# First half's router: silu, logits and the rounds of top-8 in other slots of the steps

**Profile.** How to read it: one execution, slowest core, us unless ns; L and a number is a source line. 1 busy time by engine, 2 the same in 40 slices (tenths; PEclk the granted TensorE clock), 3 DMA queues, 4 the chain that set the end, 5 groups by cost and what they waited for, 6 DMA issues and landing times.

```text
span 1070.3 us, 21269 instructions
## 1 busy us (share of the span) xinstructions
PE 991.9 (93%) x6436; PEld 845.4 (79%) x6436; DVE 729.6 (68%) x2168; ACT 591.3 (55%) x1234; POOL 672.7 (63%) x784
## 2 busy tenths in 40 slices
PE   4799999999989998879999999999999999999990
PEld 3578778777877877658898888888888888888880
DVE  4678888888877798757554787565556756765633
ACT  1155565556565555456656555555555556555642
POOL 5556666666666565267757665776666767666543
PEclk8899999999999999899999999999999999999995
DMA  6344344433333332525676666666676666666636
GB/s 191 84 103 98 100 106 103 103 99 102 102 101 97 85 81 70 182 94 168 156 223 124 160 141 168 136 158 152 160 218 158 141 155 149 147 155 143 184 54 176
DMA packets 114918, 142.56 MB, mean 133 GB/s; under 512 B 15104, under 2 KB 88064, under 8 KB 114688
## 3 DMA queue, kind: packets, MB, share of 16 engines
q1 hardware_dynamic: 86432, 105.56, 34.2%
q0 software_dynamic: 24576, 33.57, 18.1%
q10 hardware_dynamic: 3808, 2.22, 0.7%
HBM read 90.70 MB, written 29.36 MB: 112 GB/s over the span
## 4 chain that ended last, share of the span: by engine, by line
PE 52%; ACT 1%; DMA 1%; POOL 1%; issue 1%; DVE 0%; ACTq 0%; POOLq 0%; SPq 0%
PE gate_bank L1349 16%; PE attn L1349 16%; PE value_bank L1349 16%; PE turn_bank L1359 2%; DMA last<-acc_rows 0%; ACT last L1590 0%; DMA acc_rows<-y,slots_now 0%; PE attn L1432 0%; PE attn L1406 0%; POOL acc_rows L1294 0%; DVE stats L1627 0%; DVE hidden L1620 0%; ACTq L1594 0%; ACT w_hi L1482 0%; POOL rstd L167 0%
## 5 line engine op out<-in xcount | busy, mean ns | idle before, releaser
L1294 POOL DMA_INDIRECT acc_rows<-y,slots_now x128 | 205.6, 1607 | 137.4 <-issue 73.4
L787 ACT ACTIVATE probsT<-scoreT 128x356 f32<-128x356 f32 x256 | 117.7, 468 | 137.6 <-PE scoreT L618 113.3
L945 DVE CUSTOM_DVE_ANT_0 scored<-score,band 128x178 f32<-128x178 f32 x512 | 149.9, 337 | 63.3 <-PE score L589 59.4
L1620 DVE TENSOR_TENSOR hidden<-gate,value_bank 128x512 f32<-128x512 f32 x128 | 87.9, 687 | 152.7 <-ACT gate L1495 152.6
L1495 ACT ACTIVATE gate<-gate_bank 128x512 f32<-128x512 f32 x128 | 76.6, 598 | 188.3 <-PE value_bank L1349 188.3
L1349 PE MATMUL attn<-w_hi,h_hi 128*128 128x256 f32 x512 | 146.1, 285 | 0.2
L1349 PE MATMUL attn<-w_hi,h_lo 128*128 128x256 f32 x512 | 143.3, 280 | 0.0
L1349 PE MATMUL attn<-w_lo,h_hi 128*128 128x256 f32 x512 | 143.3, 280 | 0.0
L589 PE MATMUL score<-k_stack,q_stack 96*128 96x178 f32 x512 | 123.8, 325 | 7.2 <-DVE nmax L945 4.2
L589 PEld LDWEIGHTS score<-k_stack,q_stack 96*128 96x128 f32 x512 | 88.9, 194 | 37.1 <-DVE nmax L945 17.3
L618 PE MATMUL scoreT<-q_stack,k_stack 97*128 97x356 f32 x256 | 116.5, 456 | 0.0
(11 more groups left out here) (214 smaller groups left out, 2374.9 us busy)
## 6 DMA issues: line engine op xcount, KB each, us to landing
arena<-in_w SPq DMA_DIRECT2D x96, 512.0 KB, 4.0
k_stack<-high_k SPq DMA_DIRECT2D x128, 64.0 KB, 2.2
q_stack<-high_q SPq DMA_DIRECT2D x128, 64.0 KB, 2.3
arena<-in_xT SPq DMA_DIRECT2D x16, 256.0 KB, 2.9
arena<-in_x SPq DMA_DIRECT2D x16, 256.0 KB, 3.1
arena<-in_cT SPq DMA_DIRECT2D x16, 256.0 KB, 3.7
k_stack<-low_k SPq DMA_DIRECT2D x64, 64.0 KB, 2.3
q_stack<-low_q SPq DMA_DIRECT2D x64, 64.0 KB, 2.2
```

Source lines behind the costliest of these rows:

```text
L787: nc.scalar.activation(probsT[g % 2][:, u % HG, :, :].rearrange("p a s -> p (a s)"), scoreT[u % 2][:, 0:2 * SPAN], ACT.Exp, scale=1.0 / DH ...
L945: op = nc.vector.tensor_tensor_reduce(scored[t % 2][:, q, :], score[t % 2][:, q * SPAN:(q + 1) * SPAN], band[:, q, :], -1.0, BIG, ALU.add, ...
L1294: nc.gpsimd.indirect_dma_start(dram["acc"][c], bass.IndirectOffsetOnAxis(ap=now[:, m:m + 1], axis=0), y[m][:], None, compute_op=ALU.add).t ...
L1620: nc.vector.tensor_tensor(hidden[f % 2][:], gate[f % 2][:], value_bank[f % 2][:], ALU.mult).then_inc(hidden_ready, 1)
```

**Starting point.**

| what | before |
|---|---|
| time, median of 3 runs (lowest to highest) | 1070.06 us (1069.51 to 1073.17) |
| the profiled execution: its time, its span | 1072.09 us, 1070.3 us |
| busy in the span: TensorE, VectorE, ScalarE, GpSimd | 93%, 68%, 55%, 63% |
| step 9 (no router work), from one copy of x1T in slot 1 on ScalarE (271.88) to the next (297.83) | 25.95 us |
| step 10 (silu), 297.83 to 326.23 | 28.40 us |
| step 11 (logits), 326.23 to 356.23 | 30.00 us |
| step 12 (softmax, two rounds), 356.23 to 383.72 | 27.49 us |
| step 13 (two rounds), 383.72 to 410.62 | 26.90 us |
| TensorE busy in 271.9 to 297.8 | 25.04 of 25.90 us |

**Computes.**

```python
x = layernorm(x + mix(x))                  # u = x @ B.T, scan over tokens with A, h @ W.T + b
x = layernorm(x + attention(x, ctx))       # 16 heads, rotary, |i-j| <= 50, softmax
router_logits = silu(x @ router_w1) @ router_w2                       # 256 -> 128 -> 16
expert_probs = softmax(router_logits.transpose(0, 2, 1), axis=-1)     # over tokens
expert_weights, token_indices = top_k(expert_probs, 64)
expert_weights = expert_weights / (expert_weights.sum(-1, keepdims=True) + 1e-09)
gate  = silu(einsum('becd,edf->becf', gathered, w1))
value = einsum('becd,edf->becf', gathered, w2)
x = layernorm(x + scatter_add(einsum('becf,efd->becd', gate * value, w3) * expert_weights))
```

**Modification.** The silu moves from slot 9 to slot 2 of step 10. The eight matmuls of the logits move from step 11, slot 13, to step 10, slot 9; there the bank was last used by O and not by V, so they wait for O to be read, and the V projection two slots later waits for the copy of the logits (before, the R projection did). The copy and the maximum go from step 11, slot 14, to step 10, slot 10, the exponential and the scaling from step 12 to step 11. The eight rounds go to slots 15 and 1 of steps 11 to 15.

```diff
@@ -704,10 +704,10 @@
                     if t == slot(it)["OX"] and there(it, "OX"):
                         pe.wait_ge(x2_ready, it.lin(1, -1))
                         transposed(it, "OX", x2cur)
-                    if only(it, 11, t, 13):
+                    if only(it, 10, t, 9):
                         pe.wait_ge(rw2_set, 1)
                         pe.wait_ge(silu_done, 1)
-                        pe.wait_ge(freed["V"], uses(it, "V"))
+                        pe.wait_ge(freed["O"], uses(it, "O"))
                         for c in range(GB):
                             mm = nc.tensor.matmul(bank("R")[:, 0:S], rw2_placed[:, c, :], r1[:, c * S:(c + 1) * S],
                                                   start=(c == 0), stop=(c == GB - 1))
@@ -728,10 +728,10 @@
                             mm.then_inc(keep["rows_turned"], 1)
                     if t == 11 and there(it, "V"):
                         first_use(it, "V", "wv")
+                        if it.fixed and it.i == 10:
+                            pe.wait_ge(logits_kept, 1)
                         project(it, "V", wv, cT[(it.r + 1) % 2], turned_x=True)
                     if t == slot(it)["R"] and there(it, "R"):
-                        if it.fixed and it.i == 11:
-                            pe.wait_ge(logits_kept, 1)
                         if it.fixed and it.i == NB - 1:
                             pe.wait_ge(route.placed, 1)
                         pe.wait_ge(freed["OX"], uses(it, "OX") + FREED_EARLY["OX"])
@@ -882,12 +882,12 @@
                         estimate(it, "O")
                     if t == 7 and there(it, "Q"):
                         heighten(it, 1)
-                    if only(it, 10, t, 9):
+                    if only(it, 10, t, 2):
                         act.wait_ge(freed["R"], GB + FREED_EARLY["R"])
                         half = r1[:, 0:GB * S]
                         nc.scalar.activation(half, half, ACT.Silu).then_inc(silu_done, 1)
                         act.preload_act_table_set("natural_log_exp_and_others")
-                    if only(it, 12, t, 1):
+                    if only(it, 11, t, 1):
                         act.wait_ge(route.nmax_ready, 1)
                         nc.scalar.activation(route.p[:], route.p[:], ACT.Exp, bias=route.nmax[:, 0:1],
                                              accum_out=route.total[:, 0:1]).then_inc(route.exp_done, 1)
@@ -1042,14 +1042,14 @@
                         op.then_inc(freed["V"], 1)
                     if t == 13 and there(it, "Y"):
                         normalise(it, "Y", x1[(it.r + 2) % 4], x1_ready)
-                    if only(it, 11, t, 14):
+                    if only(it, 10, t, 10):
                         dve.wait_ge(logits_ready, 1)
                         nc.vector.tensor_copy(route.p[:], bank("R")[:, 0:S]).then_inc(logits_kept, 1)
                         dve.wait_ge(logits_kept, 1)
                         find_maximum(dve, route, route.p[:])
-                    if only(it, 12, t, 2):
+                    if only(it, 11, t, 2):
                         scale_probabilities(dve, route)
-                    for n, (i, at) in enumerate(((12, 7), (12, 14), (13, 1), (13, 14), (14, 1), (14, 14), (15, 1), (15, 4))):
+                    for n, (i, at) in enumerate(((11, 15), (12, 1), (12, 15), (13, 1), (13, 15), (14, 1), (14, 15), (15, 1))):
                         if only(it, i, t, at):
                             take_eight(dve, route, n)
                     if only(it, 15, t, 7):
```

**Forecast.** The prediction took TensorE as the bound where the change acts, busy 25.04 of 25.90 us in an undisturbed step. It summed 1070.06 - 0.5 (silu) - 0.6 - 0.2 (logits) = 1068.8 us, range 1066.0 to 1071.5.

**After the run.** Run time stayed within half a per cent, down by 0.29%.

The changed kernel takes 1067.72 us, median of 11 runs (1065.27 to 1071.53), beside 1070.99 us of the kernel before in the same series. The ratio is 0.9971, interval 0.9958 to 0.9985: by it, 3.1 us shorter (1.6 to 4.5).

A forecast was written before the change was run, and what follows sets the result against it.

The forecast's parts named there:

- the silu: Silu in slot 2 of step 10: TensorE stalls 2.2 us (1.5, then some 0.7), 0.5 us less than before.
- the logits: Logits' matmuls keep their cost; the 0.62 us wait for VectorE goes, and VectorE catching up during them gives 0.2 us.
- the rounds: Eight rounds in slots 15 and 1: same work, costing TensorE about the same total in short waits for maxima.
- strongest way to the other side: Rounds one slot apart make VectorE late for maxima every turn: eight waits up to 0.6 us, gains lost, about 1074 us.

**Why the time came out in the range forecast, and two of the three terms did not hold.**

The forecast was 1068.8 us, 1066.0 to 1071.5; measured were 1067.72 us. It named the right bound, TensorE in the steps of the first stage. But its gain was 1.3 us, and measured are 3.1 (1.6 to 4.5) against the kernel before in the same series. Of its three terms (the silu 0.5, the logits 0.8, the rounds nothing) the first and the last were wrong, in opposite directions, and their errors cancelled in part: that the time lies in the range is partly luck.

**The main cause, which the forecast put at nothing.** It said that the eight rounds, being the same work of VectorE, would cost about the same in slots 15 and 1. They do not. The two steps 12 and 13 were 2.49 us longer than two steps without router work, of 25.95 us each, before (27.49 and 26.90), and are 0.08 us longer after (26.17 and 25.81), with as many rounds in them. With the rounds alone put back in the changed kernel they are 27.49 and 26.91 us again, and the kernel took 1070.12 us, 0.9992 of the kernel before (0.9979 to 1.0006). Without the rounds' new slots the change gains nothing that can be told from zero. With three rounds alone moved by one slot, from 14 to 15, in the kernel before, each of the two steps fell by 0.71 us, and the kernel took 1070.19 us, 0.9988 (0.9975 to 1.0001). So 1.42 of the 2.41 us gained in the two steps are shown by a move of one slot, and their mechanism is which maxima stand behind the round on VectorE. A round holds that engine for about 1.3 us. In slot 14 it stands ahead of the maxima that the scores of slot 1 wait for, and TensorE has little else to do up to there: the profile shows 0.46 us of waiting, and those scores start 0.71 us later than without it. In slot 15 it delays the maxima that the scores of slot 2 wait for, and in front of those TensorE has the projection of K (1.89 us). The other 1.0 us also comes with the rounds, as putting them back takes it away, but its mechanism is only in part seen: a wait of 0.27 us for maxima in step 12 is gone and one for x2cur (which VectorE writes and TensorE transposes) in step 13 is 0.36 us shorter, and no run shows what shortened the second.

The step that failed is thus the one from the same work to the same cost. The forecast had added up the waits for maxima in the trace, 2.2 us, but did not ask of each which round had caused it and which matmuls stood between. Its strongest way to the other side, that rounds one slot apart make VectorE late at every turn of a step and bring about 1074 us, did not come: in steps 12 and 13, turns included, TensorE waits for no maxima in the changed kernel.

**The silu.** The forecast said that, earlier by seven slots, it would stall TensorE for 2.2 us instead of 2.7, a gain of 0.5 us. The stall was right: 1.41 us for the exponential held up behind the silu, and 0.68 us for the copy of raw_q queued behind that. The gain was not: the granted clock of TensorE fell to half behind the stall, and the projection of U took 3.62 us in place of 1.97, 1.65 us lost. With the silu alone moved, the kernel took 1072.91 us, 1.0013 of the kernel before (1.0001 to 1.0026), and its step was 1.49 us longer. There, a wait of 0.66 us for x2cur came back too, which the later stall had covered. The step that failed is that the time behind a stall is the same wherever the stall stands.

**The logits.** The forecast said that the matmuls keep their cost, that a wait of 0.62 us for VectorE goes, and that VectorE catching up gives 0.2 us. The matmuls took 3.62 us (3.69 before) and started without a wait. Steps 10 and 11 together are 58.85 us in the full change and 59.84 with the silu alone moved; the difference is 0.99 us. The traces account for it: the wait of 0.62 us is gone and so is that of 0.66 us for x2cur, which the logits in front of it now cover, and one of 0.33 us for x2T is new. The 0.8 us forecast were near it.

**The sum.** By the steps: 1.49 us lost by the silu, 0.99 gained by the logits, 2.41 gained by the rounds, 1.91 us in all; the traces show 1.96 us up to the copy in step 14, which lies in the measured interval by itself. Behind that copy, up to the second stage, the two profiled executions differ by another 3.16 us, and that part is not settled. Of it, 2.56 us are busy time of TensorE: the mean granted clock there is 0.89 in the execution before and 0.94 in the one after, so much of it is the same work at the lower clock. The kernel with the silu alone moved has the same instructions there as the kernel before, and yet took 62.49 us where the kernel before took 64.78: single executions differ by 2.3 us in that stretch. The moved rounds of steps 14 and 15 lie in it too. Their waits for maxima have not fallen (0.97 us before, 1.02 after), and what they gain there was not tested by itself; the changed kernel's 61.62 us is the shortest of the five kernels traced, the other four taking 62.49 to 64.78.

**What to carry to other kernels.**

When a piece of work on a side engine is put into a slot, ask which result stands behind it in that engine's order, when the bound engine wants that result, and which independent work the bound engine has until then: here a piece of 1.3 us was free where 1.89 us of independent matmuls came before the result was wanted, and cost 0.7 us a step one slot earlier. And compare two places of a stall by the granted clock behind them, and by the waits that each covers, as well as by their length.

**What the hardware showed that was not expected.**

Two stalls of 1.41 and 0.68 us, with two short matmuls of the turned scores between them, were followed by a granted clock of 0.50 over 3.3 us of U's projection. The same came in the two other kernels with the silu in slot 2: 0.54 over the 3.3 us behind the stalls with the rounds put back, and 0.58 over 2.9 us with the silu alone moved. One stall of 2.68 us in the kernel before was followed by 1.00. So the length of the stall alone does not decide it; what does was not tested. The Trainium skill, "TensorE: Matmul & The Clock Gate", section "What's actually happening", states that the engine's clock has two levels, 1.2 and 2.4 GHz. The trace agrees: the same eight matmuls took 1.97 us at a granted clock of 1.00 and 3.62 us at 0.50.
